# A new order of work in the first phase of a transformer-layer kernel: Gram products behind the first weight slice, means ahead of slices in flight

### What is the reference?

```python
def _layernorm(x, axis=-1, eps=1e-5):
    m = jnp.mean(x, axis=axis, keepdims=True)
    v = jnp.var(x, axis=axis, keepdims=True)
    return (x - m) / jnp.sqrt(v + eps)
...
x = x + _L0_attn_ref(_layernorm(x, axis=-1), wq, wk, wv, wo)
x = x + _L0_ffn_ref(_layernorm(x, axis=-1), gate, kernel, bias, lora_A, lora_B, lora_A_shared, lora_B_shared)
```

### What was edited?

It does four things. SP issues unit 1 when the first half of K0, instead of K1, has landed. `unit_sum` calls `between()` after slice g = 0 for units 1 and 2; for units 3, 4 and 7 it stays after g = 1. PE's list up to `mean(4)` has another order: each `gram(u)` stands behind the first half job of its unit, and `variance` and the next `mean` come earlier against the K half jobs. The K half jobs are the same 20 as before, each once; none is added and none is left out, and K4's first half with unit 0 moves from behind `gram(2)` to ahead of it.

```diff
                     if u in (1, 2) and g == 0:
-                        e.wait_ge(d_w[1 if u == 1 else 3][0], 16)
+                        e.wait_ge(d_w[0 if u == 1 else 3][0], 16)
...
-            def unit_sum(u, between=None):
+            def unit_sum(u, between=None, at=0):
...
-                    if g == 1 and between is not None:
+                    if g == at and between is not None:
                         between()
...
-            unit_sum(3, lambda: unit_diag(2))
+            unit_sum(3, lambda: unit_diag(2), 1)
...
-            unit_sum(4, lambda: unit_diag(3))
+            unit_sum(4, lambda: unit_diag(3), 1)
...
-            unit_sum(7, lambda: unit_diag(6))
+            unit_sum(7, lambda: unit_diag(6), 1)
...
             mean(0)
             kq(0, unit=0)
+            gram(0)
             kq(1, unit=0)
-            gram(0)
-            kq(2, unit=0)
             variance(0)
             mean(1)
-            for n in (0, 1, 2):
-                kq(n, unit=1)
+            kq(2, unit=0)
+            kq(0, unit=1)
             gram(1)
+            kq(1, unit=1)
+            variance(1)
+            kq(2, unit=1)
             kq(3, unit=0)
-            variance(1)
             mean(2)
             kq(3, unit=1)
-            for n in (5, 6, 7):
+            kq(4, unit=0)
+            kq(5, unit=0)
+            gram(2)
+            kq(4, unit=1)
+            variance(2)
+            kq(6, unit=0)
+            mean(3)
+            for n in (7, 8, 9):
                 kq(n, unit=0)
-            kq(8, unit=0)
-            gram(2)
-            kq(4, unit=0)
-            variance(2)
-            mean(3)
-            kq(4, unit=1)
-            kq(9, unit=0)
-            for n in (5, 6, 7):
+            kq(5, unit=1)
+            gram(3)
+            for n in (6, 7):
                 kq(n, unit=1)
-            gram(3)
-            kq(8, unit=1)
-            kq(9, unit=1)
             variance(3)
+            for n in (8, 9):
+                kq(n, unit=1)
             mean(4)
```

### Where does the old version spend its time?

How to read it: one execution, slowest core, us unless ns; L and a number is a source line. 1 busy time by engine, 2 the same in 40 slices (tenths; PEclk the granted TensorE clock), 3 DMA queues, 4 the chain that set the end, 5 groups by cost and what they waited for, 6 DMA issues and landing times.

```text
span 1523.1 us, 25006 instructions; the slowest of 8 cores (1500.7 to 1523.1 us)
## 1 busy us (share of the span) xinstructions
PE 1397.0 (92%) x9592; PEld 842.3 (55%) x9592; DVE 733.8 (48%) x772; ACT 305.7 (20%) x471; POOL 209.2 (14%) x286
## 2 busy tenths in 40 slices
PE   2589999999999899989889779998999999999998
PEld 1368579886566476546655445443444444444443
DVE  5666535043556577666667568696222122121121
ACT  0000001110344344434444345332000000000000
POOL 0000100110011111100000004686000000000000
PEclk9799999999999999999999989999999999999999
DMA  8935946792978897877674896848855655655621
GB/s 209 264 110 134 220 90 167 110 218 49 151 115 144 136 151 126 140 164 164 139 159 112 180 201 182 253 161 124 186 116 127 145 116 126 145 118 125 131 63 42
DMA packets 73664, 221.35 MB, mean 145 GB/s; under 512 B 15888, under 2 KB 15888, under 8 KB 67344
## 3 DMA queue, kind: packets, MB, share of 16 engines
q0 software_dynamic: 35264, 117.98, 47.7%
q1 hardware_dynamic: 38288, 101.78, 20.0%
HBM read 312.01 MB, written 25.69 MB: 222 GB/s over the span
## 4 chain that ended last, share of the span: by engine, by line
PE 67%; DMA 14%; DVE 8%; issue 7%; ACT 2%; POOL 0%; SPq 0%; DVEq 0%; ACTq 0%; POOLq 0%
PE psS L1167 20%; PE psF L955 11%; PE psF L1167 9%; PE psS L955 5%; PE psF L969 5%; PE psS L969 4%; PE psO L1136 3%; PE psS L1106 3%; DMA xt<-xres 2%; DMA ring<-wq 2%; DVE stats L715 2%; DMA qt<-wq 2%; DMA ring<-wk 2%; DMA lst<-lbt 2%; DMA lst<-lat 2%
## 5 line engine op out<-in xcount | busy, mean ns | idle before, releaser
L955 PE MATMUL psF<-xc,ring 128*128 128x512 bf16 (+1 forms) x1184 | 264.7, 371 | 4.6 <-DVE xc L558 4.1
L955 PEld LDWEIGHTS psF<-xc,ring 128*128 128x128 bf16 x1184 | 113.2, 99 | 115.6 <-issue 10.2
L1167 PE MATMUL psS<-xc,kbuf 128*128 128x512 bf16 x704 | 157.0, 381 | 6.0 <-DVE xt L699 6.0
L715 DVE TENSOR_REDUCE stats<-psS 128x1 f32<-128x2048 f32 x64 | 146.5, 2288 | 32.5 <-PE psS L1106 32.3
L790 DVE TENSOR_TENSOR psS<-psS,rB 128x512 f32<-128x512 f32 x44 | 30.8, 699 | 251.1 <-PE psS L1170 251.1
L969 PE MATMUL psF<-ring,xc 128*128 128x256 bf16 x1184 | 139.6, 274 | 0.0
L879 ACT ACTIVATE P_tm<-psS,stats 128x2048 bf16<-128x2048 f32 x64 | 125.7, 1964 | 45.7 <-DVE stats L715 44.4
L969 PEld LDWEIGHTS psF<-ring,xc 128*128 128x128 bf16 x1184 | 115.0, 99 | 17.3 <-issue 0.6
L955 PE MATMUL psS<-xc,ring 128*128 128x256 bf16 (+1 forms) x672 | 101.3, 314 | 23.1 <-DVE xc L558 12.7
L1167 PEld LDWEIGHTS psS<-xc,kbuf 128*128 128x128 bf16 x704 | 69.1, 98 | 90.5 <-issue 8.7
L955 PEld LDWEIGHTS psS<-xc,ring 128*128 128x128 bf16 x672 | 68.4, 103 | 54.5 <-issue 26.9
(11 more groups left out here) (142 smaller groups left out, 1646.1 us busy)
## 6 DMA issues: line engine op xcount, KB each, us to landing
kbuf<-ker POOLq DMA_DIRECT2D x64, 512.0 KB, 8.6
stgA<-xln SPq DMA_DIRECT2D x24, 1024.0 KB, 15.7
qt<-wq POOLq DMA_DIRECT2D x42, 512.0 KB, 9.2
ring<-wk POOLq DMA_DIRECT2D x32, 512.0 KB, 11.6
ring<-wv POOLq DMA_DIRECT2D x32, 512.0 KB, 14.2
ring<-wq POOLq DMA_DIRECT2D x22, 512.0 KB, 10.4
wsb<-wo POOLq DMA_DIRECT2D x16, 512.0 KB, 7.7
lst<-lat SPq DMA_DIRECT2D x16, 512.0 KB, 6.1
```

The costliest lines, as they stand in the source:

```text
L715: e.tensor_reduce(nmx[:, t % 2:t % 2 + 1], psS[:, :], AX.X, ALU.max, negate=True).then_inc(v_mx, 1)
L955: ins = e.matmul(dst, ring[w][:, kc * 128:(kc + 1) * 128], x, start=(kc == 0), stop=(kc == 31))
L1167: e.matmul(bank(n % 6), kbuf[o % 5][:, kc * 128:(kc + 1) * 128], xc2(c, kc), start=(kc == 0), stop=False)
```

### How fast was the old version?

| | us |
|---|---|
| median of 3 runs | 1523.05 |
| lowest and highest | 1521.1 and 1524.45 |
| the profiled execution | 1524.69 |
| its span on the slowest core (core 3) | 1523.1 |
| spans of the eight cores | 1500.7 to 1523.1 |

### Faster or slower?

Change in run time: -1.0%.

The change makes the kernel faster: the ratio to the kernel before is **0.9898**, 95% interval 0.9869 to 0.9928, which is 15.5 us of 1522.07 us; timed again it was 0.9889 (0.9865 to 0.9913). The forecast was 20.9 us.

A forecast was written before the change was run, and what follows sets the result against it. PE's waits for late means and K slices before mean(4) were taken as the bound; summed steps put mean(4) at 136.9 instead of 157.75 us, 20.9 us earlier, giving 1502.2 us; own range 1499 to 1505, full range 1497 to 1512.

The forecast's parts named there:

- half clock: Rival: PE's clock drops after idle gaps, gram(1) takes 3.7 us more; gain 18.8 us, 1504.3 us; chance 0.14.
- the smallest that its bounds allowed: Lowest gain: 18 us, if K0's second half is starved until unit 1 is in and gram(0) slips 5 to 7 us.
- its own marks: Signs: mean(4) at 135 to 140 us, PE waiting for K4 near 82 to 87; a K4 wait beyond 90 means wrong.
- K4's landing: Ahead of job 5 on PE: K4's slice lands at 87.0 us, its half job ends at 88.8, so job 5 starts then.
- given back later: Rival: behind mean(4), DMA queues can't follow the earlier start and PE waits; half given back is 1512.6 us; chance 0.12.
- no difference: Rival: the end hangs on something that doesn't move, the first phase only becomes waiting elsewhere; 1523 us; chance 0.05.
- Unit 1: First phase: issue at 24.0 us, not 30.85; mean(1) no longer held; centring at 52.5, not 63.7, 11.2 us gained.
- The 2.8 us that unit 1's slice g = 2 was to gain: DMA: slice g = 2 lands near 42.4 us, so K2, K3, unit 2 and K4 are each issued some 2.8 us earlier.
- as late as before: Bound on K4: its slice lands at 89.8 us as in the old kernel, leaving a gain of 18.1 us.
- Slower: Rival: K4's half job, now ahead of units 2 and 3, decides from a landing at 107.9 us; 1530 at 115; chance 0.04.
- Larger gain: Rival: more than 24 us gained, as other cores reach mean(4) later than the core used for the forecast; chance 0.03.
- unit 2's centring is then the later one: Bound ahead of job 5: K4 early, centring starts at 80.6 us and sets job 5's start; gain 22.5 us.

The follow-up runs named there:

- e1: Kernel before with only mean(1) moved ahead of K2's first half job; mean(4) started at 151.4 us on the cores' average, against 157.75 before.
- e7: Changed kernel with variance(0) and mean(1) put back behind K2's first half job; mean(4) at 143.7 us on the cores' average.
- e2: Changed kernel with unit 1's issue put back behind K1's first half; mean(4) at 145.1 us on the cores' average, against 140.3 for the changed kernel.
- e8: Changed kernel with the diagonals of units 0 and 1 put back behind slice g = 1; mean(4) at 141.2 us on the cores' average.
- e3: Changed kernel with unit 3's first slice issued only when K4's first half has landed; mean(4) at 136.5 us on the cores' average.

### Why was the prediction right, and which term was mis-sized?

The time by the ratio, 1506.6 us, lies 4.4 us above the forecast and outside the 1499 to 1505 that the forecast alone was given. It lies in the full range, 1497 to 1512, only because that was widened for the half clock and for a gain given back. On core 3, on whose rows the forecast stands, the gain of 14.7 us is below the smallest that its bounds allowed (18), and two of its own marks were missed: mean(4) came at 143.0 and not between 135 and 140, and the wait for K4 ended at 92.0, where anything beyond 90 was named as a sign of being wrong. So the mechanism was right, but one term of the sum, K4's landing, was mis-sized, and a smaller loss to the clock came on top.

**The bound** was read rightly. The means ahead of the centring were what held the first phase, PE has no gap behind it, and 16.8 of the 17.4 us by which mean(4) moved show in the mean of the spans. That speaks against the rivals "given back later" and "no difference", and the 182 us behind mean(4) are as full as before.

**Unit 1** went by the prediction: on core 3 issue at 24.4 (24.0 forecast), mean(1) 51.4 (50.4), centring 53.4 (52.5), gram(1) from 63.3 (62.5). e1, e7 and e2 show that moving mean(1) and the earlier issue each count; e8 shows no effect of the argument `at`, which the prediction had said of units 3, 4 and 7 only.

**K4 is the term that was mis-sized.** The prediction named it as the later of two bounds and as the place from which the change could even turn out slower, but had its second half land at 87.0; the wait for it ended at 92.0 on core 3. The 2.8 us that unit 1's slice g = 2 was to gain were carried through K2, K3, unit 2 and K4 as if each transfer kept its own time. The last slice of unit 1 came nearly as forecast (issue and time to landing give 46.6, forecast 46.0), but slice g = 2 had been put 3.6 us ahead of it and landed 2.4 us ahead, at 44.2, as in the trace before (44.9 and 47.3). So K2 and K3 gained 0.8 us. K3's first half then took 13.9 us from POOL's issue to SP's next one (44.65 to 58.58) instead of 12.5, unit 2 left at 58.6, not at 55.1, and its slice g = 2 took 1.0 us more than before to release K4. K4 left 4.5 us later than forecast. The first 2 us of this are common to the cores; of the other two steps the average of the eight cores shows 0.1 and 0.4 us only, so there it is 2.5 us. The bound taken for it, "as late as before", 89.8, was too narrow too: it held the transfers ahead of K4 to be no later than before, and they were. The 18 us that K4 takes beside unit 3 came out (18.2), and e3 shows that unit 3 is what made it more than 8.

**Half clock** came, but elsewhere. gram(1) ran at full rate on core 3 (3.74 us) and five others and took 4.5 to 4.6 us on two, not the 7.4 of that rival. Between 51.4 and 59.3 the granted share on core 3 was 0.79, but the 1.4 us that this cost lay under unit 1's centring. Behind the two waits for K4 it counted:

```profile
92.00:95.00 3.00, 2.97 (x16) 2.21 (x17) 2.83 (x4) 0.00 (x0) 0.00 (x0) 0.55 0.12 49
95.00:98.90 3.90, 3.90 (x34) 3.35 (x33) 2.01 (x2) 0.00 (x0) 0.00 (x0) 0.91 0.02 4
98.90:102.50 3.60, 3.60 (x66) 3.59 (x65) 0.00 (x0) 0.00 (x0) 0.00 (x0) 1.00 0.00 0
```

The share was 0.55, near the lower of the two levels (1.2 GHz), and back at 1.00 (2.4 GHz) from 98.9 on. The 48 matmuls at 92.03 took 6.9 us up to gram(2), where 5.2 us is their price at full rate: 1.7 us more. In e3, where no core waits for K4, the share between 76 and 110 was 1.00 on every core. The Trainium skill (TensorE: Matmul & The Clock Gate, "HAM oscillation — how this bites in real kernels") has it that bursts between waits run slow. Here the trace agrees for the burst behind the second wait, while the 16 matmuls behind the first still ran at full rate (1.91 us). On core 3 this makes up the difference: 20.9 forecast, less 5.0 for K4's landing and 1.7 for the clock, is 14.2, and 14.7 was measured.

**Slower** was excluded by what speaks against it in the prediction: nearly all transfers of this time were served by 92 (DMA share 0.12 from 92 to 95).

**Larger gain**: the other cores did move by up to 22.2 us (core 5, 161.4 to 139.1), but the slowest core counts. With K4 out of the way the prediction had 22.5 us, as unit 2's centring is then the later one. e3 gives 21.3 us on the average (136.5) and 19.1 on core 3 (138.6). There the centring started at 83.8 instead of 80.6, as unit 2 left late, so the same late transfers cost this bound too; behind the centring the sum held (54.85 us up to mean(4), 54.65 by the prediction).

### What carries over to other kernels?

When a wait is taken away, ask which transfer was hidden behind it, and add up again what that transfer shares its queue time with; its old duration isn't enough, its new start has to be worked out from the same shared sum. Here one wait that holds back data needed 30 us later (unit 3) was worth some 4 us more of the first phase, at the cost of two lines. And the gains of single steps need not add up: undo them one by one in the finished version as well, to see which still bears.

### What did the runs show of the hardware?

A 512 KB half slice landed 8.1 us after its issue when the next unit's slices were held back, and 18.2 us after it beside these four slices of 1 MB, which SP had issued 11 us earlier. The Trainium skill (DMA: Bandwidth & Descriptors, "Issuing engines are not separate DMA queues") says that transfers of all issuing engines run on the same 16 DMA engines and interleave; this trace agrees: on core 3 K4's second half landed at 91.7, between unit 3's third slice (90.9) and its last (about 93), though SP had issued that last one 10 us before it. The order of need had to be made by a wait at the issue.

Behind two waits of 2.9 and 3.3 us, with 16 matmuls in between, TensorE's granted share on core 3 was 0.55 between 92 and 95, near the lower level of 1.2 GHz, and 1.00 again from 98.9 on. Without waits for K4 (e3) it was 1.00 on every core between 76 and 110.
